# A matmul of a constant zero tile ahead of each chunk's transposes, in a kernel for differential attention and a mixture of experts

**Trace summary.** How to read it: one execution, slowest core, us unless ns; L and a number is a source line. 1 busy time by engine, 2 the same in 40 slices (tenths; PEclk the granted TensorE clock), 3 DMA queues, 4 the chain that set the end, 5 groups by cost and what they waited for, 6 DMA issues and landing times.

```text
span 1199.3 us, 27952 instructions
## 1 busy us (share of the span) xinstructions
PE 927.8 (77%) x8522; PEld 738.7 (62%) x8522; DVE 924.3 (77%) x2393; ACT 851.7 (71%) x2706; POOL 948.1 (79%) x1257
## 2 busy tenths in 40 slices
PE   2588787868898788967799688977799787959582
PEld 1355564647676567846677466756578576748582
DVE  1588898859997799968997799968997689946242
ACT  1598987669887777868787777878788777853140
POOL 3399999898878997899878998799878898793402
PEclk9577788669998898989898898979998788978797
DMA  3703400533246524382235623382244632245662
GB/s 115 156 1 91 104 2 14 136 110 109 78 125 161 159 69 128 111 234 71 85 106 144 192 72 118 99 236 73 85 125 125 182 92 79 81 130 172 214 194 72
DMA packets 117046, 139.39 MB, mean 116 GB/s; under 512 B 11042, under 2 KB 99490, under 8 KB 116898
## 3 DMA queue, kind: packets, MB, share of 16 engines
q1 hardware_dynamic: 112802, 129.21, 37.4%
q0 software_dynamic: 4096, 8.40, 2.4%
HBM read 107.81 MB, written 29.75 MB: 115 GB/s over the span
## 4 chain that ended last, share of the span: by engine, by line
POOL 34%; DVE 22%; PE 19%; issue 12%; ACT 6%; DMA 5%; SPq 2%; DVEq 0%; POOLq 0%; ACTq 0%
POOL exps L614 13%; POOL exps L610 11%; DVE neg_max L962 7%; POOL x_sorted_dram L630 4%; PE trans L1124 4%; ACT exps L680 4%; POOL y_back L639 3%; DVE abs_sum L972 3%; PE scores L1090 3%; PE side L1067 3%; PE side L1073 3%; POOL lam_l L604 1%; DVE stats L760 1%; DMA xg<-x_sorted_dram 1%; DVE hT L924 1%
## 5 line engine op out<-in xcount | busy, mean ns | idle before, releaser
L680 ACT ACTIVATE exps<-scores,neg_max 128x512 f32<-128x512 f32 (+3 forms) x1024 | 539.2, 541 | 74.8 <-DVE neg_max L962 72.7
L962 DVE TENSOR_REDUCE neg_max<-scores 128x1 f32<-128x512 f32 (+3 forms) x896 | 424.6, 526 | 79.4 <-PE scores L1092 75.1
L614 POOL TENSOR_TENSOR exps<-exps 128x512 f32<-128x512 f32 x320 | 406.5, 1270 | 26.7
L610 POOL TENSOR_SCALAR exps<-exps,inv_l,lam_l 128x512 f32<-128x512 f32 (+3 forms) x512 | 312.4, 616 | 59.1 <-DVE inv_l L953 42.1
L1124 PE MATMUL trans<-ident,exps 128*128 128x128 f32 x1280 | 242.6, 320 | 148.4 <-POOL exps L614 114.0
L1124 PEld LDWEIGHTS trans<-ident,exps 128*128 128x128 f32 x1280 | 161.4, 160 | 216.3 <-POOL exps L614 169.6
L1090 PE MATMUL scores<-stack 72*128 72x512 bf16 (+3 forms) x1024 | 279.9, 343 | 15.5 <-DMA stack<-parts_dram 14.9
L972 DVE TENSOR_REDUCE abs_sum<-exps 128x1 f32<-128x512 f32 (+3 forms) x448 | 224.6, 525 | 67.6 <-POOL exps L614 67.2
L687 ACT ACTIVATE diffT<-trans 128x512 f32<-128x512 f32 x320 | 194.4, 608 | 95.2 <-PE trans L1124 93.8
L680 ACT ACTIVATION_READ_ACCUMULATOR exps<-scores,neg_max 128x1 f32 x1024 | 226.1, 221 | 0.0
L1092 PE MATMUL scores<-causal_bf,ident_bf 128*128 128x128 bf16 x1024 | 215.4, 243 | 0.0
(11 more groups left out here) (142 smaller groups left out, 871.9 us busy)
## 6 DMA issues: line engine op xcount, KB each, us to landing
w_sb<-w_dram SPq DMA_DIRECT2D x120, 512.0 KB, 3.7
stack<-parts_dram SPq DMA_DIRECT2D x288, 96.0 KB
parts_dram<-parts SPq DMA_DIRECT2D x104, 128.0 KB, 2.4
xg<-x_sorted_dram SPq DMA_DIRECT2D x24, 256.0 KB, 3.6
y_sorted_dram<-y_sorted SPq DMA_DIRECT2D x24, 256.0 KB, 3.8
x_in<-x_dram SPq DMA_DIRECT2D x8, 256.0 KB, 4.6
x_res<-x_dram SPq DMA_DIRECT2D x8, 256.0 KB, 4.6
o_dram<-y_out SPq DMA_DIRECT2D x8, 256.0 KB, 2.2
```

What stands on the lines that cost most here:

```text
L610: nc.gpsimd.tensor_scalar(diff[:, ring, col:col + w], exps[:, ring, 1, col:col + w], inv_l2[:, i:i + 1], lam_l1[:, i:i + 1], ALU.mult, ALU ...
L614: nc.gpsimd.tensor_tensor(diff[:, ring, :], diff[:, ring, :], exps[:, ring, 0, :], ALU.subtract)\
L680: nc.scalar.activation(exps[:, ring, k, col:col + w], scores[:, c % 2, k, col:col + w], ACT.Exp, bias=neg_max[:, c % 2, k, i:i + 1], accum ...
L962: nc.vector.tensor_reduce(neg_max[:, c % 2, k, i:i + many], scores[:, c % 2, k, col:col + many * w].rearrange("p (i w) -> p i w", w=w), AX ...
```

**Timings so far.**

| What | Value |
|---|---|
| median of three runs | 1209.85 us |
| profiled execution, its own time | 1201.04 us |
| its span, first to last instruction | 1199.3 us |
| PE / DVE / ACT / POOL busy | 927.8 / 924.3 / 851.7 / 948.1 us |
| PE busy, 150 to 1050 us and 1050 to 1190 us | 732.2 us and 95.1 us (827.3 together) |
| granted clock of PE, mean of the span | 0.860 |
| granted clock, six stretches of 150 us from 150 to 1050 us | 0.80, 0.93, 0.90, 0.92, 0.92, 0.87 |
| granted clock, 1050 to 1190 us | 0.83 |
| 630 to 645 us | PE busy 15.00 us of 15, clock 0.77 |
| 660 to 675 us | PE busy 7.72 us of 15, clock 0.77 |
| 675 to 690 us | PE busy 12.11 us of 15, clock 1.00 |

**Reference program.**

```python
s1 = einsum('bhqd,bhkd->bhqk', q, k1) * SCALE      # causal mask on both
s2 = einsum('bhqd,bhkd->bhqk', q, k2) * SCALE
attn = softmax(s1) - sigmoid(lambda_logit)[None, :, None, None] * softmax(s2)
attn = attn / maximum(sum(abs(attn), axis=-1, keepdims=True), 1e-6)
x = layernorm(x + (attn @ v) @ Wo.T)               # heads merged before Wo
xn = (x - mean(x)) * rsqrt(var(x) + EPS) * gamma + beta
w, idx = top_k(softmax(xn @ router_w.T / TEMP), 2)
y = sum over the two experts e of w_e * (silu(xn @ W1[e]) @ W2[e])
x = layernorm(x + y + x)                           # y + residual inside, + x outside
```

**Modification.** A constant tile `keep_warm` of 128 x 512 bf16 zeros is made once. In each chunk PE first waits for ACT's copy, then multiplies the tile (with `ident_bf` as the other operand) into the `trans` bank, then waits for the difference; the transposes overwrite the bank.

```diff
+        keep_warm = sb("keep_warm", [P, 512], BF16)
...
-        CONSTS = 21 + E
+        CONSTS = 22 + E
...
+            nc.gpsimd.memset(keep_warm[:, :], 0.0).then_inc(consts_made, 1)
...
                     for n, c in chunks(b, stages, slot, LAG_TRANS):
                         m, used = earlier(n, c, 1)
+                        pe.wait_ge(diffT_copied.sem, diffT_copied.after(m, used + 1))
+                        for _ in range(1):
+                            nc.tensor.matmul(trans[:, 0:512], ident_bf[:, :], keep_warm[:, 0:512], start=True, stop=True)
                         pe.wait_ge(diff_done.sem, diff_done.after(n, c + 1))
-                        pe.wait_ge(diffT_copied.sem, diffT_copied.after(m, used + 1))
                         for i in range(NT):
                             last = nc.tensor.transpose(trans[:, i * P:(i + 1) * P],
                                                        diff[:, ring_e(n, c), i * P:(i + 1) * P], ident[:, :])
```

**Estimate beforehand.** The prediction took no engine alone to bound the loop, waits passing among PE, DVE, ACT and POOL. A +14 us price against 10 to 14 us of clock gain, leaning slightly to gain, gave 1208 us, range 1188 to 1228.

**Effect.** Slower: a run takes 0.87% more time than it did.

| What | Before | After |
|---|---|---|
| median of eleven runs each | 1206.58 us (1196.93 to 1214.64) | 1217.03 us (1211.49 to 1220.83) |
| ratio, 95% interval | | 1.0087 (1.006 to 1.0113) |
| profiled execution, its own time / span | 1201.04 / 1199.3 us | 1219.45 / 1217.7 us |
| mean granted clock of the profiled execution | 0.860 | 0.889 |

What follows compares the result with a forecast made beforehand.

Steps and rivals of the forecast that it cites:

- an even cost: Rival A in the follow-ups: each new matmul costs alike wherever it stands; 1.0024 for 11 chunks, 1.0063 for 29; no chance given.
- The new matmul holds PE for 0.22 us: Scores' 512-column matmuls: PE held about 0.22 us at high clock, 0.42 at low; 0.25 average, 80 us in all.
- The matmuls inside waits are free, about 226 are exposed and hold PE for 56 us: Before the transposes: 94 waits for POOL's difference hide the matmul; about 226 of 320 exposed at 0.25 us, 56 us.
- The price is columns: Follow-up theory, 128 columns in every chunk: cost is the columns' PE time, a quarter of 0.87%, ratio 1.002 within 0.3%.
- A quarter of the exposed time reaches the end, +14 us: Whole kernel: a quarter of the 56 us exposed reaches the end, near PE's 19% share of the chain: +14 us.
- Half to two thirds of the low-clock patches go, which gives back 10 to 14 us: Loop: filling PE's waits saves half to two thirds of the low-clock patches, 10 to 14 us of 20.
- the forecast's own rate: Loop at full clock: PE sheds about 10% of 827 busy us, 80 us; a quarter on the chain, 20 us.
- the strongest way to slower: Loop: low patches stay, exposed matmuls push scores and expert matmuls back where PE is full, 1224 us; slower over 0.5%: 0.33.

**Why the prediction was wrong.**

The forecast was 1208 us, no change; measured were 1217.03 us against 1206.58, 0.87% slower (0.6% to 1.13%). The main cause: a new 512-column matmul holds PE for 0.22 us at the high clock, and in most chunks the difference (POOL's result, which the transposes read) is there already when PE comes to it, so that PE, which works in program order, starts the transposes and what follows them later by that much. With the matmul only in the 29 of 40 chunks where PE mostly does not wait the kernel lost 0.63% (0.34% to 0.93%), and with it only in the other 11 nothing (ratio 1.0001, 0.9965 to 1.0038); with it left out and only the waits reordered the ratio is 1.0022 (0.9991 to 1.0052). That the 512 columns cost the time is shown; that they cost it only outside the waits is what the timeline shows and these two runs agree with, though they alone do not exclude an even cost (0.24% and 0.63%).

- "The new matmul holds PE for 0.22 us": right. In the trace of after the transposes start 0.23 us behind it (657.62 to 657.85). By the Trainium skill, TensorE: Matmul & The Clock Gate, Part 1, matmuls of 512 columns follow each other at 426.7 ns at 1.2 GHz and at 215.7 ns at 2.4 GHz; the rows of this case agree, 0.42 and 0.22 us.
- "The matmuls inside waits are free, about 226 are exposed and hold PE for 56 us": near. In the trace of after 243 of the 320 have no wait behind them and hold PE for 64 us. Four in a row in the 11 waiting chunks, 352 matmuls and so more than in the change, cost 0.24% (-0.03% to 0.52%), where four in all chunks cost 5.27% (4.78% to 5.77%); an even cost, with nothing for the clock, would have made 1.45% of it.
- "The price is columns": with 128 columns in place of 512 in every chunk the ratio is 0.9988 (0.9964 to 1.0012). The instruction, its weight load, its bank and the order of the waits are all in that kernel, and it lost nothing; its clock was a little higher than before's, 0.871 against 0.855.
- "A quarter of the exposed time reaches the end, +14 us": not measured by itself. The net loss of 10.5 us is what is left of this price after the clock's gain; between one and four matmuls a chunk, 53 us of 211 came through, 25%, also net of a rise of the clock from 0.890 to 0.952.
- "Half to two thirds of the low-clock patches go, which gives back 10 to 14 us": this is the step that failed. The clock did rise over the whole program, from a median of 0.855 to 0.890, but about half of the rise in the profiled pair lies in the first batch (0.72 to 0.92 between 50 and 150 us), which the forecast had not counted in its PE time. From 150 to 1190 us, which it had counted, the mean rose from 0.88 to 0.90 only (the forecast took 0.90 for the loop before; the trace has 0.88 to 0.89). From the first transposes of the second batch to the last ones it rose from 0.889 to 0.906, a seventh of what was missing, and against the kernel with the matmul left out (0.876) a quarter. By the forecast's own rate, 20 us for all of the low patches, that is 3 to 5 us in place of 10 to 14, and 14 less 3 to 5 is 9 to 11 us slower, where 10.45 were measured. This is a sum with the forecast's own rates, not a measurement of the two terms.

And the rise in the first batch brought little: PE was busy 83 us in place of 88 there with 40 new matmuls in it, POOL stayed busy 94 us of 100 between 50 and 150 us, and from the first transposes to those of the second batch it took 102.4 us in place of 103.5. With four matmuls in every chunk the clock was 0.99 there and it took 102.2.

The table has the time between two transposes of a batch, summed over batches two to eight, with the granted clock in it, from one profiled execution of each kernel but the one with four matmuls in every chunk. In the first stretch PE seldom waits, in the second mostly.

| Kernel | from chunk 10 to 31 | from chunk 31 to 38 |
|---|---|---|
| before | 492.8 us, 0.90 | 167.7 us, 0.79 |
| new order of waits, no matmul | 484.3 us, 0.91 | 166.5 us, 0.76 |
| 128 columns in every chunk | 479.9 us, 0.93 | 170.6 us, 0.76 |
| one in the 11 waiting chunks | 490.4 us, 0.91 | 167.8 us, 0.83 |
| four in the 11 waiting chunks | 477.0 us, 0.93 | 170.4 us, 0.98 |
| one in the other 29 chunks | 500.8 us, 0.92 | 164.1 us, 0.77 |
| the change | 502.1 us, 0.92 | 161.7 us, 0.81 |

The first stretch is longest in the two kernels that have 512-column matmuls in it, 147 of them. The second is not longer with 49 of them, and with 168 it is 170.4 us, where the kernels without any there took 166.5 to 170.6.

How the loss splits into a price and a gain of the clock stays open. In the first stretch the five kernels without a 512-column matmul there are faster with a higher clock, from 492.8 us at 0.90 to 477.0 at 0.93, so a gain where PE is seldom waiting is not excluded. In the kernel with four matmuls in the waiting chunks (median clock 0.907, and no faster) such a gain and the loss by the 53 groups with no wait behind them may cancel. A fit shows how little the medians alone decide: 0.093 us for every new matmul wherever it stands, a quarter of it with 128 columns, and 5.7 us back for each 0.01 of the clock stay inside the intervals of all seven ratios; for the change that would be 30 us of price and 20 us of gain. Against it speak the timeline, in which the matmul at 662.00 stands inside a wait and delays nothing, and the first batch: by that fit, with the clock's gain spread evenly over the span, it would be 6 us shorter (3.7 us for 40 matmuls, less 9.8 for the clock), and it was 1.1 us.

The same page of the Trainium skill (Terms, and Part 1, HAM oscillation) prices a low clock at half of the time spent in it. In the first batch a mean of 0.72 is 56% of the time at 1.2 GHz, one of 0.92 is 16%, and so an estimate by that page is 103.5 x 0.40 / 2, about 21 us less. The trace shows PE busy 5 us less with 17 us of new matmuls in it, near to that, but the batch only 1.1 us shorter: the measurement decides, and the price of that page is one of PE's time here, not of the span, when POOL is waited for.

The forecast also had the strongest way to slower in it, unchanged low patches and 1224 us. The loss came by that way in the main, with most of the low patches still there, and was 7 us less.

Not all of what the two profiled executions differ by, 18.4 us, can be put down to the new matmul. From the start of the last transposes to the end before took 122.4 us and after 133.5 us; without the matmul and only the waits reordered this part took 133.3 us as well. The medians of eleven runs differ by 10.45 us, and that is the number to explain.

**What to carry to other kernels.**

Work put into an idle slot of an in-order engine is free only in those iterations in which the engine really waits there, so count them one by one: here 94 waits stood against 320 insertions, and 74 of the 94 sat in the same 11 of 40 chunks batch after batch. Estimate the clock's gain by stretches: the mean of the span rose from 0.860 to 0.889 in the profiled pair, but about half of that fell in a first batch that got only 1 us shorter (102.4 us against 103.5). To keep PE busy without loss, put the filler only in the waiting iterations, or keep it so narrow that its hold is small (0.06 us here); but neither made this kernel faster (1.0001 and 0.9988).

**What the runs showed of the hardware.**

- The granted clock answered to the filler in order of its PE time: medians of 0.871 with 128 columns a chunk, 0.890 with 512, and 0.952 with four times 512. Position or grouping mattered too: 352 matmuls, four at a time in the waiting chunks, gave 0.907, and 320 spread over all gave 0.890.
- Where POOL was busy 94 us of 100, the first batch, a granted clock of 0.72, 0.92 and 0.99 gave 103.5, 102.4 and 102.2 us between the same two transposes.
- The stretch after the last transposes took 122.4 us in one execution of before, and 128.9 to 133.7 us in the profiled executions of the seven other kernels, whose program is the same there but which all have the tile and the new order of waits ahead of it. With one profile of each kernel this can't be put down to anything.
